# A sorted mixture of experts: routing by halves, rows that carry both results' data, sums on GpSimd, the scan's inputs behind the last block, and base products ahead of the ReLU

## The chip, the core and the metric

The kernel runs on one core of one Trainium2 chip, as one program: TensorE (PE, with its weight loads as PEld), VectorE (DVE), ScalarE (ACT), GpSimd (POOL) and the queue engine SyncE (SP) each run their own list of instructions, and semaphores order them. The metric is the device time of one execution in microseconds; of several executions the median is taken.

## What is computed

The input is 8 sequences of 512 rows of 128 numbers, fp32. Two layers run over them; the second one is made of an MoE feed-forward, a selective scan and the same MoE again:

```python
x = x + 0.5 * adapter_ffn(layernorm(x))     # f1: base + one of 8 adapters a sequence
x = x + attention(layernorm(x))
x = x + 0.5 * adapter_ffn(layernorm(x))     # f2
x = x + 0.5 * moe(layernorm(x))             # MoE 1
x = x + selective_scan(layernorm(x))
x = x + 0.5 * moe(layernorm(x))             # MoE 2
```

The MoE has 8 experts of 128 x 512, and every row goes to two of them:

```python
scores = sigmoid(xf @ gate_w + bias)
top_scores, top_idx = top_k(scores, 2)
top_scores = top_scores / (sum(top_scores, -1) + 1e-06)
hact = gelu(einsum('th,ehi->tei', xf, up_w) + up_b)
eo = einsum('tei,eih->teh', hact, down_w) + down_b
combined = sum of eo[t, e] * 0.1 * w[t, e] over the two chosen e
shared = (gelu(xf @ sw_up + sb_up) @ sw_down + sb_down) * 0.1
out = (shared + combined) / (max|shared + combined| + 1e-06)
```

The adapter feed-forward is `x @ W_base + b_base + relu(x @ Wa_down[i] + ba_down[i]) @ Wa_up[i] + ba_up[i]`, where i is chosen for each sequence.

## The kernel before

**Order of the program.** Set-up, f1 (about 30 to 112 us of the trace), attention (to about 545), f2 (to 652, with the MoE's logits worked into it), MoE 1 (`moe_ffn`, from 652.35), a barrier at 991.2, the scan (to 1285.5), and MoE 2 (to the end at 1583.4).

**Adapter step** (`adapter_ffn`, one step a sequence). PE makes the down product `f_pA` (L437), ACT takes its ReLU into `f_aT` (L486), and PE then does, for each of four tiles, the base product (L446) and the adapter's product (L448) into the same bank `f_pY`. PE waits for the ReLU (`a_ready`) ahead of the first base product.

**The sorted MoE.** The 4096 rows (32 tiles of 128) times two results are sorted by expert, each half of the sequences for itself (4 sequences, 16 tiles, 39 blocks a half, TB = 78 blocks in all). A block is 128 sorted rows of one expert.

- DVE makes the routing in one chain of links over all 32 tiles (L1586 to L1634): two maxima, weights, ranks, places. PE supplies the ranks by two products (L1725, L1727). Most links are 256 wide.
- GpSimd then scatters rows to `sorted_rows` in DRAM by indirect DMAs of one tile and one result each (L1485, 64 an MoE). A row has 130 numbers: 128 of data, the target of the result, and its weight. Since target and weight differ between the two results, `mark` (L1480) writes them anew before each of the four groups of 16 scatters, and waits where the tiles are still being read. The last group of 16 is issued one scatter at a time between the first blocks' results (`put`, L1491, an indirect DMA to `pair_rows`).
- Meanwhile PE, ACT and DVE do the shared expert: for each sequence up products (L1708), a gelu (L1530), down products (L1715), a copy (L1553) and a bias (L1639).
- Then the blocks. PE's order is turn(j+2) (L1738, a transpose of the block's rows `m_xb`), up product (j+1) (L1746), down product (j) (L1755). ACT copies the turned rows (L1537) and takes four gelus (L1544). DVE copies the target (L1684), adds the bias (L1686), multiplies by the weight (L1690). GpSimd puts the block.
- SP's queue for each block: load the rows (L1417, `load_block`, 8 buffers), then load the expert's 256 KB of up weights (L1423, `load_up`, 6 buffers, which waits until the product that read that buffer has ended). SP takes its instructions in order, so what stands behind a wait is held with it.
- In the second half, SP loads the results of the first half back (L1434, 256 KB each, at blocks 11, 18 and 23), and DVE adds them and normalises in five pieces a sequence (L1652 to L1666). The results of the last four sequences follow behind the last block.
- In MoE 1 alone, the scan's first inputs (the *lead*) are worked into the second half by tables of block numbers: PE products (L1950 to L1986, `LEAD_AT`), ACT work, DVE's silu, GpSimd's `inputs_pool` (L1924 to L1942), and stores on SP (L1909, L1917), the stores ahead of the last results' loads.

These lines of the block loop fix what waits for what:

```python
def load_block(j):
    if j >= X_BUFS: sp.wait_ge(s.y_ready, j - X_BUFS + 1)
def load_up(j):
    if j >= U_BUFS: sp.wait_ge(s.bup_done, j - U_BUFS + 1)
```

## Time and profile before

| | us |
|---|---|
| median of 3 executions (lowest to highest) | 1595.42 (1592.18 to 1600.97) |
| the profiled execution, its own time | 1585.43 |
| its span, first to last instruction | 1583.4 |

Busy shares of the span: PE 81%, DVE 61%, ACT 52%, GpSimd 43%; the mean granted TensorE clock is 0.891 of full speed. The page splits the span by engine and by line; the chain of work that ended last goes back through PE (L1755 4%, L1746 4%, L1708 2%). The rows further down are from four views: busy time by stage (one line a stretch: its length, then busy microseconds and instructions of each engine, then the granted clock, the DMA share and GB/s), groups of instructions by line (count, busy time, mean ns, and the idle time of the engine just before them with what ended it), the timeline (start, duration, instruction, with the idle time before it in square brackets), and one line's instructions.

### The profile page before, as it was taken

The numbers are of one execution on the slowest core, as the hardware profiler recorded it, in microseconds if no ns is written. First come the engines' busy times: TensorE is split into PE (matmuls) and PEld (weight loads), VectorE is DVE, ScalarE is ACT, GpSimd is POOL, SyncE is SP. The second block draws the span as 40 slices with busy tenths as digits, with TensorE's granted clock in tenths as the row PEclk, the third lists the DMA queues.
The fourth block names the chain that finished last, engine by engine and source line by source line (L and its number), as shares of the span: only waits on it lengthen the run. The fifth ranks groups of instructions, "written<-read, shape, count | busy, mean of one in ns | idle before, by whom it ended". The sixth has DMA issues, their size and how long they took to land. (4 is left out here: it accounts for less than half of the span.)

```text
span 1583.4 us, 30226 instructions
## 1 busy us (share of the span) xinstructions
PE 1283.3 (81%) x8434; PEld 727.8 (46%) x8434; DVE 966.3 (61%) x2076; ACT 828.5 (52%) x1990; POOL 687.0 (43%) x886
## 2 busy tenths in 40 slices
PE   2886899999999698885789881899998789369993
PEld 1762222222222276553689871122221157258983
DVE  5676788898988177500223646699999940013465
ACT  0220788888888434421356571576675443136662
POOL 4022222322120212474455432688887717555542
PEclk9995899999999799695889896799999979589996
DMA  5940222212220110112457632444444311346774
GB/s 121 205 111 1 71 72 72 70 41 71 80 71 22 19 16 2 53 50 85 123 155 204 203 103 72 143 159 142 146 138 147 109 55 47 103 132 178 221 219 129
DMA packets 161935, 164.76 MB, mean 104 GB/s; under 512 B 31389, under 2 KB 113771, under 8 KB 161800
## 3 DMA queue, kind: packets, MB, share of 16 engines
q1 hardware_dynamic: 150592, 145.92, 32.7%
q0 software_dynamic: 9088, 16.94, 3.1%
q8 instruction: 63, 1.03, 0.3%
q14 instruction: 72, 0.59, 0.1%
q10 hardware_dynamic: 2120, 0.28, 0.1%
HBM read 115.45 MB, written 45.90 MB: 102 GB/s over the span
## 5 line engine op out<-in xcount | busy, mean ns | idle before, releaser
L1192 DVE TENSOR_REDUCE at_nm<-at_mx 128x2 f32<-128x1024 f32 x256 | 303.9, 1220 | 40.3 <-PE at_mx L1035 38.9
L1138 ACT ACTIVATE at_probs<-at_ring 128x512 f32<-128x512 f32 x512 | 269.1, 604 | 47.3 <-PE at_ring L1047 45.8
L1544 ACT ACTIVATE m_hidden<-m_pU,mw_up_b 128x128 f32<-128x128 f32 x624 | 178.9, 372 | 125.2 <-PE m_pU L1746 85.6
L1491 POOL DMA_INDIRECT pair_rows<-m_y,m_y_id x156 | 152.8, 980 | 206.3 <-DVE m_y L1690 124.1
L1755 PE MATMUL m_pD<-m_down_all,m_hidden 128*128 x1248 | 177.7, 288 | 46.1 <-ACT m_hidden L1544 38.1
L1755 PEld LDWEIGHTS m_pD<-m_down_all,m_hidden 128*128 128x128 f32 x1248 | 161.6, 202 | 51.1 <-issue 50.7
L2236 POOL TENSOR_TENSOR ss_hc<-ss_h,ss_c_all 128x512 f32<-128x512 f32 x128 | 162.0, 1273 | 51.6 <-DVE ss_h L2406 44.3
L1746 PE MATMUL m_pU<-m_hidden,m_up_now 128*128 128x128 f32 x1248 | 175.4, 286 | 4.6 <-issue 3.9
L1047 PE MATMUL at_ring<-at_qq,at_kk 51*128 51x512 bf16 x512 | 163.4, 386 | 7.1 <-ACT at_probs L1138 6.0
L1035 PE MATMUL at_mx<-at_kk,at_qq 48*128 48x512 bf16 x512 | 156.1, 399 | 12.8 <-DVE at_nm L1192 8.2
L1746 PEld LDWEIGHTS m_pU<-m_hidden,m_up_now 128*128 128x128 f32 x1248 | 161.8, 202 | 7.3 <-issue 7.3
L2406 DVE TENSOR_TENSOR_SCAN ss_h<-ss_pA,ss_beta 128x512 f32<-128x512 f32 x128 | 155.3, 1215 | 15.3 <-issue 6.2
L1485 POOL DMA_INDIRECT sorted_rows<-mw_rows,m_index x128 | 128.3, 1002 | 58.1 <-issue 37.9
L1686 DVE TENSOR_TENSOR m_yt<-m_pD,mw_down_b 128x128 f32<-128x128 f32 x156 | 45.4, 291 | 162.4 <-PE m_pD L1755 89.5
L1059 PE MATMUL at_po<-at_probs,at_va 128*32 128x512 f32 x1024 | 138.1, 612 | 0.1
L2271 PE MATMUL ss_pY<-ss_hc,ss_total 128*32 128x512 f32 x256 | 126.8, 646 | 13.0 <-POOL ss_hc L2236 13.0
L2371 ACT ACTIVATE ss_pA<-ss_dtb,ss_a_neg 128x512 f32<-128x512 f32 x128 | 87.5, 684 | 45.0 <-DVE ss_h L2406 44.8
L727 POOL CAST at_nmp<-at_nm 128x16 bf16<-128x16 f32 x32 | 6.3, 198 | 228.5 <-DVE at_nm L1192 228.5
L1639 DVE TENSOR_TENSOR m_xT_all<-m_xT_all,m_down_b 128x512 f32<-128x512 f32 x16 | 11.1, 694 | 140.5 <-ACT m_xT_all L1553 99.0
L2427 DVE TENSOR_TENSOR ss_beta<-ss_pX,ss_b_all 128x512 f32<-128x512 f32 x128 | 85.1, 670 | 11.5 <-PE ss_pX L2256 11.4
L1035 PEld LDWEIGHTS at_mx<-at_kk,at_qq 48*128 48x128 bf16 x512 | 33.6, 95 | 124.3 <-DVE at_nm L1192 70.3
L1715 PE MATMUL m_pD<-m_down,m_hidden 128*128 128x128 f32 x512 | 69.8, 290 | 16.1 <-issue 15.8
(314 smaller groups left out, 2017.1 us busy)
## 6 DMA issues: line engine op xcount, KB each, us to landing
m_up_now<-in_L_ffn_up_w_dram SPq DMA_DIRECT2D x156, 256.0 KB
ss_dtb<-ss_dt_rows SPq DMA_DIRECT2D x128, 256.0 KB
sorted_rows<-empty_row SPq DMA_DIRECT2D x2, 5070.0 KB, 40.6
m_xb<-sorted_rows SPq DMA_DIRECT2D x156, 65.0 KB
m_hidden<-pair_rows SPq DMA_DIRECT2D x32, 256.0 KB
at_qq<-q_stack SPq DMA_DIRECT2D x64, 96.0 KB, 2.2
at_kk<-k_stack SPq DMA_DIRECT2D x64, 96.0 KB, 2.3
m_down_all<-in_L_ffn_down_w_dram SPq DMA_DIRECT2D x16, 256.0 KB, 4.3
```

The costliest lines, as they stand in the source:

```text
L1035: last = pe.matmul(mx[parity][:, c, :], qq[rows(parity, STACK), pair, q_at:q_at + P], kk[rows(parity, STACK), pair, :], start=True, stop=True)
L1047: pe.matmul(ring[bank][:, :], kk[rows(h, STACK + 3), h // 2, tile * P:(tile + 1) * P], qq[rows(h, STACK + 3), h // 2, :], start=True, stop ...
L1059: last = pe.matmul(po[VW * h4:VW * (h4 + 1), :], va[:, tile, group * GH + h4, :], probs[:, (slot % 2) * GH + h4, :], start=(tile == 0), st ...
L1138: act.activation(probs[:, (slot % 2) * GH + ORDER[j], :], ring[bank][:, :], ACT.Exp, scale=SCALE).then_inc(s.exp_done, 1)
L1192: dve.tensor_reduce(nm[group % 2][:, 2 * (pair % 2) + parity, 2 * half:2 * half + 2], mx[parity][:, :, :], AX.X, ALU.max, negate=True).the ...
L1485: pool.indirect_dma_start(sorted_rows, bass.IndirectOffsetOnAxis(ap=index[:, k, at_tile:at_tile + 1], axis=0), v.rows[:, at_tile, :], None ...
L1491: pool.indirect_dma_start(pair_rows, bass.IndirectOffsetOnAxis(ap=y_id[j % Y_BUFS][:, :], axis=0), y[j % Y_BUFS][:, :], None, bounds_check ...
L1544: act.activation(hid[j % T_BUFS][:, k, :], pU[j % 2][:, k * P:(k + 1) * P], ACT.Gelu, bias=v.up_b[:, bass.ds(e, 1), k:k + 1].rearrange("p ...
L1746: last = pe.matmul(pU[j % 2][:, k * P:(k + 1) * P], up_now[j % U_BUFS][:, k * P:(k + 1) * P], xT[j % T_BUFS], start=True, stop=True)
L1755: last = pe.matmul(pD[j % 2][:, 0, :], hid[j % T_BUFS][:, k, :], down_all[:, bass.ds(e, 1), k, :].rearrange("i a d -> i (a d)"), start=(k ...
L2236: pool.tensor_tensor(hc[m % HC_RING][:, :], h[m % HC_RING][:, :], c_all[old % 2][:, :], ALU.mult).then_inc(y.hc, 1)
L2406: dve.tensor_tensor_scan(h[m % HC_RING][:, :], pA[m % A_RING][:, :], beta[m % B_RING][:, :], 0.0, ALU.mult, ALU.add).then_inc(y.h, 1)
```

## The change

1. **Adapter step**: the four base products stand ahead of the wait for the ReLU; the four adapter products follow it.
2. **Routing by halves**: the chain runs for 16 tiles (links 128 wide), up to the places, then again for the other 16; the list of blocks is made after both. The ranks of half 0 and half 1 lie in two spare banks and stand on PE at t = 0 and t = 2 of the shared expert.
3. **Rows**: 133 numbers, with the second result's target and weight, the differences to the first result's, and the first expert. The scatters need no `mark`. GpSimd issues 39 scatters before the first put and alternates from there.
4. **DVE per block**: two small links (`pick`) find which result a row is, from the expert of the block.
5. **SP**: four up loads ahead of everything, then load_block(j), load_up(j+4).
6. **Sums**: the results are added on GpSimd for sequences 0 to 3 in the second half, and 5 and 7 behind the last block; 4 and 6 on DVE. The rest of a sequence is normalised in three pieces.
7. **Lead**: PE's, ACT's and DVE's part stands behind the last block, `inputs_pool` on DVE, and its stores behind the loads of the last results.

```diff
                 if old is not None:
-                    pe.wait_ge(s.a_ready, old + 1)
                     pe.wait_ge(s.y_free, old + 1)
                     for c in range(NC):
                         pe.matmul(pY[:, c, :], xT[old % XT_RING][:, c * P:(c + 1) * P], w.wbase[:, :],
-                                  start=True, stop=False)
+                                  start=(c == 0), stop=False, skip_group_check=True)
+                    pe.wait_ge(s.a_ready, old + 1)
+                    for c in range(NC):
...
-RANK_AT = 1
+RANK_AT = (0, 2)
-ROW = D + 2
+ROW = D + 5
+AHEAD = 6
+U_AHEAD = U_BUFS - 2
+ADD_AT = {8: 0, 13: 1, 18: 2, 23: 3}
-LEAD_AT = {14: 3, 19: 4, 22: 5, 25: 6, 28: 7, 36: 8, 38: 9}
-LEAD_POOL_AT = {30: (0, 1), 31: (2,), 32: (3,), 33: (4, 5), 37: (6, 7), 38: (8,)}
...
-            for half in range(HALVES):
-                for k in range(2):
-                    sp.wait_ge(scattered[half][k], 16 * HT)
-                for j in range(HB):
-                    load_block(half * HB + j)
-                    load_up(half * HB + j)
+            for j in range(U_AHEAD):
+                load_up(j)
+            for half in range(2):
+                sp.wait_ge(scattered[half], 16 * 2 * HT[half])
+                for j in range(HB[half]):
+                    load_block(FIRST_BLOCK[half] + j)
+                    if FIRST_BLOCK[half] + j + U_AHEAD < TB:
+                        load_up(FIRST_BLOCK[half] + j + U_AHEAD)
...
+            pool.wait_ge(s.placed, 1)
+            for n in range(2 * HT[0]):
+                scatter(n)
+            pool.wait_ge(s.placed, 2)
+            behind = 2 * HT[0] + AHEAD
+            for n in range(2 * HT[0], behind):
+                scatter(n)
+            for j in range(TB):
+                if behind + j < 2 * NT:
+                    scatter(behind + j)
+                put(j)
+                if j - HB[0] in ADD_AT:
+                    add_results(ADD_AT[j - HB[0]], ADD_AT[j - HB[0]])
...
-                dve.tensor_copy(y_id[j % Y_BUFS][:, :], xb[:, j % X_BUFS, ID:ID + 1])
+                pick.begin(j)
+                pick.link(dve.tensor_tensor(is_first[j % 2][:, :], xb[:, j % X_BUFS, GATE], gate_of[:, j:j + 1], ALU.is_equal))
+                pick.link(dve.scalar_tensor_tensor(out=pair[j % 2][:, :], in0=xb[:, j % X_BUFS, OTHER],
...
-                if lead is not None and j - HB in LEAD_AT:
-                    scan_lead_pe(pe, g, q=ahead, s=lead, t=LEAD_AT[j - HB])
...
+            if lead is not None:
+                for t in range(4, 8):
+                    scan_lead_pe(pe, g, q=ahead, s=lead, t=t)
```

**Where instructions stand now.** SP's queue in MoE 1, before, around the second and third block (the load of a block's rows, the reading of its expert's number, the load of its up weights):

```order
L1423 DMA m1_up_now1<-in_L1_ffn_up_w_dram 128x512
L1417 DMA m1_xb<-sorted_rows0 128x130
L1410 TENSOR_LOAD m1_expert_of
L1410 ISA x2
L1423 ISA
L1423 DMA m1_up_now2<-in_L1_ffn_up_w_dram 128x512
```

The same queue now, from the fourth up load to the second block's rows:

```order
L1442 DMA m1_up_now3<-in_L1_ffn_up_w_dram 128x512
L1436 DMA m1_xb<-sorted_rows0 128x133
L1429 TENSOR_LOAD m1_expert_of
L1429 ISA x2
L1442 ISA
L1442 DMA m1_up_now4<-in_L1_ffn_up_w_dram 128x512
```

Block 2's rows stood ahead of block 2's up load; block 0's rows now stand behind up load 3 and ahead of up load 4, and so on through the loop.

GpSimd in MoE 1, before, from the third mark of its rows to the first blocks' results (a mark and 16 scatters stand twice more ahead of it):

```order
L1480 COPY mw_rows<-mw_idw 128x16x2
L1485 DMA sorted_rows0<-mw_rows,m1_index 9984x130 x16
L1480 COPY mw_rows<-mw_idw 128x16x2
L1485 DMA sorted_rows0<-mw_rows,m1_index 9984x130
L1491 DMA pair_rows0<-m1_y0,m1_y_id0 8192x128
L1485 DMA sorted_rows0<-mw_rows,m1_index 9984x130
L1491 DMA pair_rows0<-m1_y1,m1_y_id1 8192x128
```

GpSimd at the same place now, from the end of the scan's constants:

```order
L1948 MEMSET ss_xT1 128x514
L1948 MEMSET ss_xT2 128x514
L1501 DMA sorted_rows0<-mw_rows,m1_index 9984x133 x39
L1507 DMA pair_rows0<-m1_y0,m1_y_id0 8192x128
L1501 DMA sorted_rows0<-mw_rows,m1_index 9984x133
L1507 DMA pair_rows0<-m1_y1,m1_y_id1 8192x128
```

39 scatters stand in one row where 49 stood in four groups with a mark ahead of each; 25 alternate with results where 15 did.

PE in the second half of MoE 1, before, at one of the blocks with a lead step (`ss_` names are the scan's):

```order
L1755 MATMUL m1_pD0<-m1_down_all,m1_hidden0 128x128
L1738 MATMUL m1_pU3<-identf,m1_xb 128x128
L1957 MATMUL ss_zx<-ss_xT0,ss_diag_k 128x512 x3
L1746 MATMUL m1_pU0<-m1_hidden0,m1_up_now2 128x128 x4
L1410 TENSOR_LOAD m1_expert_of
```

PE now, from the last down product of MoE 1 to its end:

```order
L1806 MATMUL m1_pD1<-m1_down_all,m1_hidden0 128x128
L2005 MATMUL ss_zx<-identf,ss_xn 128x128 x4
L2012 MATMUL ss_zx<-ss_xT0,ss_diag_k 128x512 x3
L2035 MATMUL ss_zy<-ss_us,ss_w_bc 32x512
L2036 MATMUL ss_zy<-ss_us,ss_w_dt 64x512
L2005 MATMUL ss_zx<-identf,ss_xn 128x128 x4
L2041 MATMUL ss_zy<-ss_dt_low,ss_w_dtp 128x512
L2012 MATMUL ss_zx<-ss_xT1,ss_diag_k 128x512 x3
```

The lead's products stood between the blocks' turns and up products; all of them now follow the last block.

## Rows read from the trace of the kernel before

**Rows 1.** Busy time by stage: both MoEs' front, MoE 1's tail.

```profile
core 0: us, PE busy (x) PEld busy (x) DVE busy (x) ACT busy (x) POOL busy (x), PEclk, DMA share, GB/s
652.35:758.50 106.15, 79.36 (x353) 54.08 (x354) 23.67 (x50) 31.08 (x53) 58.90 (x71) 0.76 0.25 73
...
958.00:991.20 33.20, 0.01 (x1) 0.00 (x0) 20.53 (x62) 0.62 (x1) 4.32 (x4) 0.56 0.23 72
...
1285.50:1382.80 97.30, 68.91 (x353) 49.13 (x354) 21.60 (x50) 30.75 (x54) 51.10 (x53) 0.80 0.27 80
```

**Rows 2.** Timeline of PE, one block in MoE 2's second half.

```profile
1447.18 0.27 PE L1738 MATMUL m_pU<-identf,m_xb 128*128 128x128 f32 x1
1447.29 1.06 PE L1746 MATMUL m_pU<-m_hidden,m_up_now 128*128 128x128 f32 x8
...
1449.07 0.27 PE L1738 MATMUL m_pU<-identf,m_xb 128*128 128x128 f32 x1
```

**Rows 3.** Groups by line, PE, whole span: the adapter steps.

```profile
L446 PE MATMUL f_pY<-wbase,f_xT 128*128 128x128 f32 x128 | 28.4, 305 | 8.5 <-ACT f_aT L486 8.5
```

**Rows 4.** Busy time by stage, of L1755 alone (8 instructions a block).

```profile
758.50:811.60 53.10, 20.81 (x121) 18.70 (x120) 0.81 0.48 130
1382.80:1439.75 56.95, 20.90 (x137) 18.54 (x136) 0.88 0.49 135
871.40:958.00 86.60, 36.60 (x248) 33.27 (x248) 0.92 0.49 143
1471.30:1557.90 86.60, 46.80 (x351) 42.32 (x349) 1.00 0.70 207
```

**Rows 5.** Timeline, GpSimd, PE and ACT: the scatters of both MoEs and the shared expert.

```profile
671.46 1.24 POOL L1485 DMA_INDIRECT sorted_rows<-mw_rows,m_index  x1 [7.99 <-DVE m_index L1625]
...
674.79 3.60 PE L1708 MATMUL m_pU<-m_xT_all,m_up 128*128 128x512 f32 x8
...
681.80 3.60 PE L1708 MATMUL m_pU<-m_xT_all,m_up 128*128 128x512 f32 x8
...
689.72 1.53 PE L1708 MATMUL m_pU<-m_xT_all,m_up 128*128 128x512 f32 x3 [0.75 <-issue]
...
741.91 0.59 ACT L1553 COPY m_xT_all<-m_pD 128x512 f32<-128x512 f32 x1 [21.30 <-remote]
...
753.05 0.43 PE L1738 MATMUL m_pU<-identf,m_xb 128*128 128x128 f32 x2 [1.63 <-ACT m_xT_all L1553]
...
1303.68 1.11 POOL L1485 DMA_INDIRECT sorted_rows<-mw_rows,m_index  x1 [8.84 <-DVE m_index L1625]
...
1344.67 0.27 PE L1715 MATMUL m_pD<-m_down,m_hidden 128*128 128x128 f32 x1 [0.23 <-issue]
...
1376.71 0.69 PE L1738 MATMUL m_pU<-identf,m_xb 128*128 128x128 f32 x2 [23.08 <-ACT m_xT_all L1553]
```

**Rows 6.** Timeline of GpSimd: a put right behind a scatter, in MoE 2.

```profile
1386.92 0.97 POOL L1491 DMA_INDIRECT pair_rows<-m_y,m_y_id  x1 [0.30 <-issue]
```

**Rows 7.** Timeline of PE and SP: an up product's end and the loads behind it.

```profile
753.87 1.85 PE L1746 MATMUL m_pU<-m_hidden,m_up_now 128*128 128x128 f32 x8 [0.39 <-ACT m_hidden L1537]
...
755.90 0.34 SPq L1423 DMA_DIRECT2D m_up_now<-in_L_ffn_up_w_dram  x1
756.28 0.43 SPq L1417 DMA_DIRECT2D m_xb<-sorted_rows  x1
```

**Rows 8.** The page's DMA issues: KB each, median us from issue to landing.

```profile
at_qq<-q_stack SPq DMA_DIRECT2D x64, 96.0 KB, 2.2
...
m_down_all<-in_L_ffn_down_w_dram SPq DMA_DIRECT2D x16, 256.0 KB, 4.3
```

**Rows 9.** Timeline of DVE and GpSimd: block weights beside GpSimd's element work, MoE 1.

```profile
942.36 0.29 DVE L1690 TENSOR_SCALAR m_y<-m_yt,m_xb 128x128 f32<-128x128 f32 x1
...
944.28 1.50 DVE L1690 TENSOR_SCALAR m_y<-m_yt,m_xb 128x128 f32<-128x128 f32 x1
...
944.40 1.28 POOL L1924 TENSOR_TENSOR ss_nd<-ss_wm,ss_edt 128x512 f32<-128x512 f32 x1
```

More of the change, by code:

```diff
@@ L1296, with half_mask @@
 EXPERT_LOADS = 16 * E1
+def half_mask(v, half):
+    first = E1 * FIRST_TILE[half]
+    return v.in_half[:, first:first + E1 * HT[half]]
 def make_moe_constants(pool, v):
@@ L1352, in load_shared, with moe_ffn @@
     sp.dma_start(m.down_b[:, :], row_to_all(ins["L1_ffn_sb_down"])).then_inc(into, 16)
-def moe_ffn(nc, g, v, m, ins, dram, sem, tag, ahead=None, lead=None, spare=None, out=None):
+def moe_ffn(nc, g, v, m, ins, dram, sem, tag, spare, ahead=None, lead=None, out=None):
     s = m.s
@@ L1359, in moe_ffn @@
     xT_all, logit, gate_b = m.xT_all, m.logit, m.gate_b
-    scattered = [[sem(f"{tag}_scattered{h}{k}") for k in range(2)] for h in range(HALVES)]
+    scattered = [sem(f"{tag}_scattered{half}") for half in range(2)]
     xb_in = [sem(f"{tag}_xb_in{i}") for i in range(X_BUFS)]
@@ L1564, in _ @@
                     take_turned(j + 2)
-                if lead is not None and j - HB in LEAD_AT:
-                    scan_lead_act(act, g, q=ahead, s=lead, t=LEAD_AT[j - HB])
+            if lead is not None:
+                for t in range(3, 10):
+                    scan_lead_act(act, g, q=ahead, s=lead, t=t)
         @block.vector
@@ new lines, in _ @@
+            for half in range(2):
+                chain.begin(half)
+                choose(half)
+                put_in_place(half)
+                chain.end()
+            listing = Chain(dve, s.list_step, LIST_STEPS)
+            listing.begin(0)
+            for half in range(2):
+                listing.link(dve.tensor_tensor(passed[:, FIRST_BLOCK[half]:FIRST_BLOCK[half + 1], :],
+                                               v.blocks[:, 0:HB[half]].unsqueeze(2).broadcast_to([P, HB[half], E1]),
+                                               end[half][:, :].unsqueeze(1).broadcast_to([P, HB[half], E1]), ALU.is_ge))
@@ L1669, in finish @@
                     last.then_inc(s.x_done, 1)
-                if piece == 4 and out is None:
+                if piece == 2 and out is None:
                     last = take_stats(dve, g, b, s.x_done, b + 1)
@@ L1675, in finish, with add_late @@
                         take_variance(dve, g, lead.var, slice(b, b + 1), 3 * b)
+            def add_late(b, n):
+                tiles = slice(b * NC, (b + 1) * NC)
+                late.begin(n)
+                dve.wait_ge(y_in[b % 2], 32 * (b // 2 + 1))
+                for k in range(2):
+                    last = dve.tensor_tensor(acc[:, tiles, :], acc[:, tiles, :], yb[b % 2][:, k, :, :], ALU.add)
+                    late.link(last)
+                late.end()
+                dve.wait_ge(s.added, b)
+                dve.sem_inc(s.added, 1)
+            pick = Chain(dve, s.pick, 2)
             dve.wait_ge(v.loaded, BIAS_LOADS)
@@ L1770, in _ @@
                     turn(j + 2)
-                if lead is not None and j - HB in LEAD_AT:
-                    scan_lead_pe(pe, g, q=ahead, s=lead, t=LEAD_AT[j - HB])
                 if j + 1 < TB:
@@ L1777, in _ @@
                 e = after
+            if lead is not None:
+                for t in range(4, 8):
+                    scan_lead_pe(pe, g, q=ahead, s=lead, t=t)
 NS = 16
@@ L2487, in macaron @@
                 lead = scan_banks(nc, scan, tiles, "ss")
-                moe_ffn(nc, g, v, m1, ins, (places.sorted[0], places.pairs[0]), sem_once, "m1", ahead=q, lead=lead, spare=lead.zy)
+                moe_ffn(nc, g, v, m1, ins, (places.sorted[0], places.pairs[0]), sem_once, "m1", (lead.zy, lead.zx), ahead=q, lead=lead)
             nc.all_engine_barrier()
```

312 lines of the change are left out of this document (153 added, 159 removed).

## The prediction

> **What bounds the kernel now.** I read the split of the span first. PE is busy for most of it, and the chain that ended last goes back through PE's block products; so a stage is worth what it costs PE to get through it. I then read both MoEs stage by stage. In steady state a block costs PE 1.90 us (1449.07 - 1447.18, [rows 2]), with its two products back to back. 78 blocks at that pace are 148 us. The stage rows show that the MoE is far from that at three places.
>
> First, the front: from the MoE's start to the first block's down product it takes 106.15 us in MoE 1 and 97.30 in MoE 2 [rows 1]. Second, the stretch behind it, where GpSimd alternates scatters and puts: 15.1 blocks in 53.10 us and 17.1 in 56.95 [rows 4]; 1.90 apiece would be 28.7 and 32.5, so 24.4 us are lost in each. Third, the second half of MoE 1: 31 blocks in 86.60 us, where MoE 2 gets through 43.9 in the same time [rows 4]. Between these stages the loop runs at its own pace. The change touches all three, the queue that feeds the loop, and the adapter steps.
>
> **Adapter steps.** The PE waits 8.5 us in all for the ReLU in front of the base products [rows 3]. Four base products take 4 x 0.305 = 1.2 us a step, and need only the rows and the weight. Put ahead of the wait, they cover it: 8.5 over 16 steps is 0.53 us each, and less than 1.2 even if only half of the steps wait. Nothing else waits for them, as their bank's own wait stands ahead of both. If another engine is late next in half of the steps, half of it is lost. I take -7, bounds -4 and -8.5.
>
> **Lead out of the loop.** The second half of MoE 1 loses 86.60 - 31 x 1.90 = 27.7 us; that of MoE 2, which has the same results' loads and sums but no lead, 86.60 - 43.9 x 1.90 = 3.2. The difference, 24.5, goes with the lead: its PE products, its ACT functions between the gelus, and GpSimd's and DVE's part. All leave the loop, and I take -23. What they cost behind the last block is the tail: the stage of 33.20 us in which PE does nothing and DVE works 20.53 [rows 1]. PE's part hides there. DVE gets six products of 128x512, which GpSimd does in 1.28 each [rows 9], so at most 7.7 us, plus stores that now come last; it gives two of four sequences' sums to GpSimd. MoE 2's tail only gains that. I take +2 for both tails together, bounds -3 and +8.
>
> **Front of the MoEs.** The first scatter is issued 19.1 us after the start (671.46 - 652.35, and 18.2 in MoE 2, [rows 1, 5]). Half the width on some 26 links, one wait for PE and a mark less make that about 5.5 us earlier: 13.6. Then, once GpSimd has issued indirect DMAs for a while, the shared expert nearly stops: PE's weight loads and products are spaced by gaps that no engine releases, ACT sits 21.30 us until something remote arrives, which it does at 741.91, when the long run of scatters ends, and in MoE 2 PE then waits 23.08 us for the same ACT copy. The first such gap on PE stands at 689.72 in MoE 1, 18 us after the first scatter; in MoE 2 at 1344.67, 41 us after it [rows 5]. Undisturbed, the shared expert takes about 60 us, an estimate: the fifth sequence's up product is at 681.80, 29.4 us in, and they follow each other by 7.01 (681.80 - 674.79); three more are 21, and the last products with their copies some 10. The first turned block, which waits for its end, is at 753.05 and 1376.71 [rows 5], 100.7 and 91.2 us in, so 40.7 and 31.2 late, out of 52.2 us (to 741.91) and 32.0 of this crawl: 72 of 84, or 0.85 us lost for each.
>
> After: 39 scatters of 1.28 (0.97 and 0.30 idle, [rows 6]) run from 13.6 to 64 after the start, released at 66. The crawl sets in 18 to 41 us after the first, at 31.6 to 54.6, lasts 34 to 11 us, and costs 29 to 9.5. The first down product follows the shared expert by 6 us: at 66 + 9.5 to 66 + 29, that is 75.5 to 95. Against 106 and 97 that is -30.5 to -11 and -21.5 to -2. I take the middle of both, since each MoE showed one end: -33 in sum, bounds -52 and -13.
>
> **Alternating stretch.** 25 scatters stand between puts, where 15 stood. The stretch lost 24.4 us to 15 of them, 1.63 each; ten more are +16.3 in each MoE, +33. The rows' nearest price is their own, so I take it. The lower bound is GpSimd's own pace: a pair is 2 x 1.28 = 2.56, 0.66 over a block, and 25 of them lose 16.5, which would be -8 each. Bounds: -16 and +33. Front and stretch together come to 0.
>
> **SP's queue.** Block j's rows are now requested only behind up load j+3, which waits until block j-3's up product has ended. Before, SP ran some six blocks ahead. An up product ended at 755.72, the load behind it was issued at 755.90 and the next rows at 756.28 [rows 7]: 0.56 from end to request. Then they must land. By PE's order the turn of block j starts 2.78 us after that up product's end (three products of 0.89 and one turn of 0.11: 1447.29 is 0.11 behind the turn and 1.78 ahead of the next, [rows 2]). The loop then holds two blocks in 0.56 + landing + 1.0. No row has the landing of the 67 KB itself: a 96 KB load lands in 2.2 us, a 256 KB one in 4.3 [rows 8]. At 2.2 the loop is 3.76 for two blocks, just under 3.80, and costs nothing. But each such load stands behind a 256 KB load on the same queue; with 2.7 it is 2.13 a block, +0.23. That's the upper bound, as the rows are no 256 KB. I take half, +0.1 for the 104 blocks outside the alternating stretches (2 x 52): +10, bounds 0 and +24. The loads of results of 256 KB at three places of each second half now come right ahead of rows that have little lead. Each can hold the loop by one landing, 4.3 less the 2.2 it would have had: 2.1 and more; I take 3 an MoE, +6, bounds 0 and +16.
>
> The Trainium skill, "DMA: Bandwidth & Descriptors", section "Anatomy of one DMA — SWDGE (gpsimd) path", gives a fixed 2.0 us and a slope per byte for a transfer; for 67 KB that is an estimate of 2.2 us, by which this term would be 0 and the sum lower by 10. It is stated for DMAs from GpSimd's queue; [rows 8] agree at 96 KB, on SP's.
>
> **DVE and GpSimd in the loop.** `pick` adds two links on one or two columns to DVE's three instructions a block (L1690 takes 0.29 of a block's 1.90 us, [rows 2, 9]); they wait on rows, not on PE. The sums of 1.28 on GpSimd slow DVE's weight product beside them, as L1690 shows: 0.29 alone, 1.50 beside a GpSimd product [rows 9]. Eight such sums an MoE lie in different blocks, and `m_pD` and `m_y` have buffers for the delay. I cost both at 0; if every sum reached PE, 16 x 1.2 = 19 us.
>
> The Trainium skill, "SBUF — State Buffer", section "SBUF: two separate sides", says that DVE and GpSimd share one port pair by an exclusive lock, held for a whole instruction. That speaks against moving sums to GpSimd. The trace agrees that one waits (1.50 for 0.29); by that rule as a cost on PE the sum would be up to 19 higher.
>
> **Sum.** -7 - 23 + 2 - 33 + 33 + 10 + 6 = -12. The profiled execution took 1585.43 us, 10 less than the median of 1595.42; the differences are laid on the median. Forecast: 1583.
>
> **Rivals.**
>
> *A, the block stretch keeps GpSimd's pace.* If a pair costs 2.56 rather than 3.53, the stretch gives -16 instead of +33: 1583 - 49 = 1534; with half of it 1558. For: scatter and put are issued 0.30 apart for stretches [rows 6]. Against: the losses were alike in both MoEs.
>
> *B, the long run of scatters, slower.* 39 scatters without a mark in between leave no pause at which late semaphores arrive. If the crawl sets in 8 us after the first scatter, since nothing interrupts it, it lasts from 22 to 66, costs 37, and the first down product comes at 103: -3 and +6 instead of -33 in sum. That gives 1619. It turns the change into a loss once the crawl starts less than about 22 us after the first scatter: 7 us before the middle that I took cost 2 x 6 = 12. At MoE 1's 18 us the time is already 1583 + 2 x 10 = 1603. For: MoE 1's row. Against: MoE 2's 41.
>
> *C, gains and losses cancel.* Rows land in 2.7 us: SP's loop costs 24 instead of 10 and the time is 1597. For: the queue order. Against: 2.2 for 96 KB.
>
> **How the numbers follow.** The forecast, 1570 to 1587: 0.37. A, 1534 to 1570: 0.13. C, within 0.5% (1587 to 1603, about what a measurement of this kernel can tell from no change): 0.20. B, above 1603: 0.30. Faster 0.50, same 0.20, slower 0.30. The range takes in most of A's half-way case and B to its price, and leaves out about 0.1 on either side: 1545 to 1618.
>
> **What would show it.** Adapter: no PE wait for `f_aT`. Lead: as many down products in MoE 1's second half as in MoE 2's. Front: the first down product 76 to 95 us after the MoE's start, with ACT's long remote wait ending once. Stretch: 3.5 us a block until the 25th. SP: a steady block above 1.9, with PE or ACT waiting at the turn (L1738's line). The forecast is wrong if the first down product comes later than 97 us, if the stretch runs at 2.6, or if the steady block is above 2.1.

## The result, and the profile after

The changed kernel takes 1669.03 us (median of ten runs, 1662.70 to 1673.63) against 1593.14 for the kernel before beside it (1589.09 to 1600.97): a ratio of 1.0469, interval 1.0444 to 1.0493. It is slower by 76 us. The prediction was 1583 with a range to 1618; both the direction and the range were wrong.

The profiled execution after took 1679.18 us (span 1677.4), that of before 1585.43. The first lies above all ten of its runs and the second below all ten, so the two profiles differ by 94 us where the medians differ by 76; stage differences below add up to the former. The MoE's start is DVE's first routing instruction; the other marks are the ends of the down products of blocks 0, 26 and 77 on PE's timeline.

| stage | before, us | after, us | difference |
|---|---|---|---|
| launch to MoE 1's start | 652.35 | 642.2 | -10.2 |
| MoE 1: start to block 0 | 106.15 | 109.4 | +3.3 |
| block 0 to block 26 | 74.3 | 91.2 | +16.9 |
| block 26 to block 77 | 125.2 | 133.1 | +7.9 |
| MoE 1's last block to MoE 2's start | 327.5 | 339.1 | +11.6 |
| MoE 2: start to block 0 | 97.3 | 109.1 | +11.8 |
| block 0 to block 26 | 74.0 | 86.7 | +12.7 |
| block 26 to block 77 | 101.0 | 137.9 | +36.9 |
| MoE 2's last block to the end | 25.5 | 28.7 | +3.2 |

These are four of the stages of after as windows (columns as in [rows 1]: length, then PE, PEld, DVE, ACT and POOL busy, granted clock, DMA share, GB/s):

```profile
642.18:751.60 109.42, 72.51 (x355) 50.70 (x355) 29.83 (x92) 32.43 (x54) 48.01 (x57) 0.77 0.22 63
...
842.80:975.90 133.10, 109.02 (x857) 103.27 (x857) 78.73 (x321) 69.04 (x253) 62.96 (x65) 0.95 0.52 150
...
1315.00:1424.10 109.10, 71.97 (x355) 51.54 (x355) 28.36 (x92) 31.84 (x54) 38.57 (x39) 0.77 0.22 64
1510.80:1648.70 137.90, 111.48 (x858) 105.58 (x857) 72.32 (x287) 69.08 (x253) 61.34 (x60) 0.91 0.54 154
```

PE is not the limit of any of them: in the front it is busy 72.51 of 109.42 us, in MoE 2's last 51 blocks 111.48 of 137.90. The question is what it waits for in each.

**The front.** GpSimd's timeline of after has the first scatter 14.0 us after the MoE's start, and the last of MoE 1's first 39 at 705.64, both as forecast:

```profile
656.22 1.25 POOL L1501 DMA_INDIRECT sorted_rows<-mw_rows,m_index  x1 [4.04 <-DVE m_index L1650]
...
705.64 0.97 POOL L1501 DMA_INDIRECT sorted_rows<-mw_rows,m_index  x1 [0.30 <-issue]
```

PE's timeline of the shared expert beside it, and the first turned block:

```profile
667.77 1.72 PE L1766 MATMUL m_pD<-m_down,m_hidden 128*128 128x128 f32 x11
669.85 0.27 PE L1766 MATMUL m_pD<-m_down,m_hidden 128*128 128x128 f32 x1 [0.35 <-issue]
...
704.43 0.37 PE L1766 MATMUL m_pD<-m_down,m_hidden 128*128 128x128 f32 x1 [3.13 <-issue]
...
710.75 0.55 PE L1766 MATMUL m_pD<-m_down,m_hidden 128*128 128x128 f32 x1 [0.36 <-issue]
711.44 5.84 PE L1759 MATMUL m_pU<-m_xT_all,m_up 128*128 128x512 f32 x8
...
747.07 0.43 PE L1789 MATMUL m_pU<-identf,m_xb 128*128 128x128 f32 x2 [1.62 <-ACT m_xT_all L1574]
```

And PE's busy time, clock and DMA share in the three pieces of that front:

```profile
642.18:669.85 27.67, 27.20 (x117) 0.90 0.34 100
669.85:710.75 40.90, 7.05 (x19) 0.52 0.29 85
710.75:751.60 40.85, 38.26 (x220) 0.94 0.06 16
```

The crawl of [rows 5] (PE's instructions come singly, with gaps that no engine releases) begins at 669.85, 13.6 us after the first scatter, and ends at 710.75, five after the last. Within it PE gets 7.05 us of work done in 40.90; before and behind it PE is busy nearly all the time. In MoE 2 the first scatter is at 1327.27 and the first gap at 1342.32, 15 us later.

**Blocks 27 to 77.** The turn's group after (count, busy time, mean ns, then PE's idle time in front of it and what ended it):

```profile
L1789 PE MATMUL m_pU<-identf,m_xb 128*128 128x128 f32 x156 | 49.8, 322 | 58.7 <-DMA m_xb<-sorted_rows 45.4 <-issue 8.3 <-ACT m_xT_all L1574 3.0
```

PE stands 45.4 us in front of turns for the block's rows, 13.7 and 20.0 of them in the last 51 blocks of the two MoEs; before, that line waited for nothing but the shared expert's last copies. SP's queue and PE side by side show the loop (SP's rows, then PE's; start, us, engine):

```profile
868.82 0.34 SPq L1442 DMA_DIRECT2D m_up_now<-in_L_ffn_up_w_dram  x1
869.20 0.43 SPq L1436 DMA_DIRECT2D m_xb<-sorted_rows  x1
...
873.98 0.34 SPq L1442 DMA_DIRECT2D m_up_now<-in_L_ffn_up_w_dram  x1
874.36 0.43 SPq L1436 DMA_DIRECT2D m_xb<-sorted_rows  x1
...
878.32 0.34 SPq L1442 DMA_DIRECT2D m_up_now<-in_L_ffn_up_w_dram  x1
...
892.46 0.34 SPq L1442 DMA_DIRECT2D m_up_now<-in_L_ffn_up_w_dram  x1
893.77 1.70 SPq L1453 DMA_DIRECT2D m_hidden<-pair_rows  x4
895.51 0.43 SPq L1436 DMA_DIRECT2D m_xb<-sorted_rows  x1
...
902.66 0.35 SPq L1442 DMA_DIRECT2D m_up_now<-in_L_ffn_up_w_dram  x1
```

```profile
867.81 0.83 PE L1797 MATMUL m_pU<-m_hidden,m_up_now 128*128 128x128 f32 x6
...
872.57 0.33 PE L1789 MATMUL m_pU<-identf,m_xb 128*128 128x128 f32 x1 [1.08 <-DMA m_xb<-sorted_rows]
872.74 1.06 PE L1797 MATMUL m_pU<-m_hidden,m_up_now 128*128 128x128 f32 x8
...
876.91 0.33 PE L1789 MATMUL m_pU<-identf,m_xb 128*128 128x128 f32 x1 [0.32 <-DMA m_xb<-sorted_rows]
```

An up product ends at 868.64 (867.81 + 0.83), rows are requested at 869.20, their turn starts at 872.57, and its up product ends at 873.80, which lets the next pair out at 873.98. That is 0.56 + 3.37 + 1.23 = 5.16 us for two blocks. The next round is 0.56 + 2.55 + 1.23 = 4.34. Two blocks at 1.90 would be 3.80. Over the 32 turns behind block 26 that waited so, request to turn took 2.44 to 4.85 us, 2.85 in the median. Where the loads of results stand in the queue, two blocks take 10.20 us (892.46 to 902.66).

### The profile page after: what moved, and what is told of

It reads as the page before. It is cut to its first block and busy times, and to the rows that moved or that the text cites. A ratio compares the mean times of both kernels' runs of the same rounds, so it can differ in the third digit from the quotient of the medians.

```text
span 1677.4 us, 30619 instructions
## 1 busy us (share of the span) xinstructions
PE 1316.1 (78%) x8442; PEld 743.3 (44%) x8442; DVE 1044.2 (62%) x2450; ACT 834.3 (50%) x1988; POOL 704.2 (42%) x896
## 5 line engine op out<-in xcount | busy, mean ns | idle before, releaser
L1806 PE MATMUL m_pD<-m_down_all,m_hidden 128*128 x1248 | 185.2, 296 | 45.0 <-ACT m_hidden L1565 38.0
L1806 PEld LDWEIGHTS m_pD<-m_down_all,m_hidden 128*128 128x128 f32 x1248 | 167.6, 209 | 51.3 <-issue 51.3
L1036 PE MATMUL at_mx<-at_kk,at_qq 48*128 48x512 bf16 x512 | 157.3, 402 | 12.7 <-DVE at_nm L1193 8.0
L2461 DVE TENSOR_TENSOR_SCAN ss_h<-ss_pA,ss_beta 128x512 f32<-128x512 f32 x128 | 155.1, 1214 | 13.6 <-issue 6.1
L1501 POOL DMA_INDIRECT sorted_rows<-mw_rows,m_index x128 | 126.0, 984 | 60.7 <-issue 36.6
L2326 PE MATMUL ss_pY<-ss_hc,ss_total 128*32 128x512 f32 x256 | 128.0, 650 | 12.0 <-POOL ss_hc L2291 11.8
L1766 PE MATMUL m_pD<-m_down,m_hidden 128*128 128x128 f32 x512 | 71.0, 285 | 69.2 <-issue 69.1
L1766 PEld LDWEIGHTS m_pD<-m_down,m_hidden 128*128 128x128 f32 x512 | 67.0, 201 | 78.8 <-issue 78.7
L2482 DVE TENSOR_TENSOR ss_beta<-ss_pX,ss_b_all 128x512 f32<-128x512 f32 x128 | 85.2, 670 | 18.1 <-PE ss_pX L2311 18.1
```

Source lines behind the costliest of these rows:

```text
L1036: last = pe.matmul(mx[parity][:, c, :], qq[rows(parity, STACK), pair, q_at:q_at + P], kk[rows(parity, STACK), pair, :], start=True, stop=True)
L1766: last = pe.matmul(pD[t % 2][:, c, :], hidden[t % 2][:, k, c * P:(c + 1) * P], m.down[:, k, :], start=(k == 0), stop=(k == NI - 1))
L1806: last = pe.matmul(pD[j % 2][:, 0, :], hid[j % T_BUFS][:, k, :], down_all[:, bass.ds(e, 1), k, :].rearrange("i a d -> i (a d)"), start=(k ...
L2461: dve.tensor_tensor_scan(h[m % HC_RING][:, :], pA[m % A_RING][:, :], beta[m % B_RING][:, :], 0.0, ALU.mult, ALU.add).then_inc(y.h, 1)
```

## The experiments

All ratios are to the kernel before on the same chip. Parts of the change were undone, or done alone in the kernel before; then the scatters' pauses and spacing were tried by themselves. Theory "crawl": the unbroken run of scatters stops the shared expert, and the front is lost there. Its rival "queue": SP's order alone makes the kernel slower. A third says that the lead or the base products cost something.

**e1_queue**: after with the SP order of before.

```diff
-            for j in range(U_AHEAD):
-                load_up(j)
...
-                    if FIRST_BLOCK[half] + j + U_AHEAD < TB:
-                        load_up(FIRST_BLOCK[half] + j + U_AHEAD)
+                    load_up(FIRST_BLOCK[half] + j)
```

> The changed kernel with one part undone: SP again loads block j's rows and then its own up weights, with no up loads ahead of the scatters. Theory queue (rows requested behind an up load that waits for block j-3's product): blocks 27 to 77 took 137.9 us in MoE 2 after the change and 101.0 before, and the lead-free loop of MoE 1 should take some 27 us less than the 133 it took; so about 64 us less than the changed kernel, 1595 to 1615 us, and no wait of PE for the rows at L1789. Rival (the loop is held by DMA traffic or by the wider rows, and the wait at the turn would only move to another line): 1655 us or more. The front of both MoEs stays as it is in both theories, first down product about 109 us after the MoE's start.

1624.63 us, ratio 1.0241 (1.0213 to 1.0269), where after has 1.0469: 36 us back, not the 64 expected, but far from the rival. The turn no longer waits for rows, and MoE 1's last 51 blocks take 116.4 us instead of 133.1, MoE 2's 112.9 instead of 137.9. The first down products still come 105.6 and 107.6 us after the starts, where after has 109.4 and 109.1. So the queue is half of the loss, and the front is nearly all of another kind.

**e5_ahead3**: after, with three up loads ahead of the rows (`U_AHEAD = 3`, where it was `U_BUFS - 2`, that is 4), so that a block's rows wait for a product one block earlier.

> The changed kernel with three up loads ahead instead of four: block j's rows then stand behind the wait for block j-4's product, not j-3's, and everything else is as changed. Theory lookahead (the rows lose because two blocks must hold 0.56 us, the landing and a product): one block more of time, 1.9 us, is more than any wait seen at the turn (up to 1.4), so the waits for the rows go and it gains as much as the old order of the queue did, some 37 us from the changed kernel: 1618 to 1632 us. Rival (it is the place behind a 256 KB load in the queue that makes the rows late, whatever the lookahead): 1645 us or more.

1639.77 us, 1.0352 (1.0317 to 1.0387). The turn's group there:

```profile
L1789 PE MATMUL m_pU<-identf,m_xb 128*128 128x128 f32 x156 | 44.9, 290 | 12.8 <-DMA m_xb<-sorted_rows 9.1 <-ACT m_xT_all L1574 3.0 <-ACT m_hidden L1565 0.7
```

45.4 us of waiting for rows became 9.1. That is 18.5 us by the ratios, half of what the old order gives and less than expected; how far rows run ahead of loads is shown to be a cause. In the traces the last 51 blocks take 120.1 and 115.7 us, 35 less than in after, where e1 gives 42. What e1 gains beyond it was not taken apart; results' loads ahead of rows with little lead are a candidate.

**e2_pauses**: after; GpSimd waits for a scatter's landing behind every eighth one, and in the alternating stretch at every fourth block.

```diff
+            def land(n):
+                half = n // (2 * HT[0])
+                pool.wait_ge(scattered[half], 16 * (n + 1 - half * 2 * HT[0]))
...
                 scatter(n)
+                if n % 8 == 8 - 1:
+                    land(n)
```

> The changed kernel with GpSimd waiting, after each eighth scatter, until it has landed, and in the alternating stretch after each fourth block. Theory run (the shared expert stalls when GpSimd issues indirect DMAs for more than some 13 us without a pause): runs of 8 x 1.28 = 10 us with pauses of 2 us, so the shared expert ends about 60 us after the start, the first down product comes at 70 to 80 us instead of 109, minus 60 to 75 us in both MoEs together; the six waits in the alternating stretch cost up to 2 us each, up to 24; 1595 to 1635 us. Rival (the stall follows from the number of scatters, not from an unbroken run): the front stays at 105 us or more and the pauses add to it: 1665 to 1690 us.

1596.69 us, 1.0058 (1.0028 to 1.0087): 65 us back, against after. GpSimd's timeline shows a pause, and PE's group of the shared expert's down products (busy, mean ns, idle before them) shows that nothing stopped it; in after the same group (L1766) sat idle for 69.2 us:

```profile
667.96 0.97 POOL L1501 DMA_INDIRECT sorted_rows<-mw_rows,m_index  x1 [0.30 <-issue]
672.34 0.97 POOL L1501 DMA_INDIRECT sorted_rows<-mw_rows,m_index  x1 [3.41 <-DMA sorted_rows<-mw_rows,m_index]
```

```profile
L1776 PE MATMUL m_pD<-m_down,m_hidden 128*128 128x128 f32 x512 | 59.5, 275 | 0.0
```

The first down products come at 74.3 and 72.6 us. The blocks of half 0 gain little (89.3 and 83.9 us to block 26).

**e14_before_pauses**: the kernel before, with a wait for the landing behind each eighth scatter.

```diff
+                    if t % 8 == 7:
+                        pool.wait_ge(scattered[half][k], 16 * (t + 1))
```

> The kernel before with nothing of the change, but a wait for the landing after each eighth scatter of its first three groups. Theory run: the stall of the shared expert goes here too: the first down product at 75 to 85 us instead of 106 and 97; 35 to 55 us less in all: 1530 to 1552 us. Rival (the stall is a matter of the change's rows and order): no gain, and up to 8 us for the waits: 1585 to 1595 us.

1564.09 us, 0.9895 (0.9861 to 0.9930), less of a gain than expected. The first down products move from 106.15 and 97.3 to 78.6 and 76.8, 48 us, but the next 26 blocks take 86.9 and 88.2 instead of 74.3 and 74.0, and give 27 of it back: the disturbance that the shared expert no longer meets is met by the blocks. The crawl was a cost of the kernel before as well. How it broke there, in GpSimd's and PE's timelines of before (the last two lines are from MoE 2):

```profile
693.94 0.21 POOL L1480 COPY mw_rows<-mw_idw 128x32 f32<-128x32 f32 x1 [1.45 <-DMA sorted_rows<-mw_rows,m_index]
...
695.19 3.73 PE L1715 MATMUL m_pD<-m_down,m_hidden 128*128 128x128 f32 x32
...
703.54 0.59 PE L1715 MATMUL m_pD<-m_down,m_hidden 128*128 128x128 f32 x3 [0.18 <-issue]
...
715.40 0.23 POOL L1480 COPY mw_rows<-mw_idw 128x32 f32<-128x32 f32 x1
...
1326.84 0.21 POOL L1480 COPY mw_rows<-mw_idw 128x32 f32<-128x32 f32 x1 [1.53 <-DMA sorted_rows<-mw_rows,m_index]
1327.83 1.34 POOL L1485 DMA_INDIRECT sorted_rows<-mw_rows,m_index  x1 [0.78 <-POOL mw_rows L1480]
```

After 16 scatters GpSimd waited for their landing and rewrote the marks; PE recovered about a microsecond later and crawled again 9.6 us on (703.54 - 693.94). The next mark, at 715.40, had no landing to wait for, and the crawl went on through it: the wait frees PE, not the mark. In MoE 2 the first 16 scatters passed without a gap on PE; the gap at 1344.67 [rows 5] belongs to the second run, which began at 1327.83, 17 us before it. The change removed these waits with the marks.

**e11_p16**: as e7 below, with the landing awaited behind every 16th scatter.

> As the run with all scatters first, but with a wait for the landing after each sixteenth scatter instead of each eighth: unbroken runs of 20 us. Theory run (the shared expert stalls after some 13 us of unbroken indirect DMAs, and comes free at a pause): each run stalls it for some 7 us, three or four times, so the first down product comes at 85 to 105 us instead of 74: 1570 to 1600 us. Rival (any slower mean rate helps, an unbroken run is not the point): the mean spacing is 1.42 us against 1.55, so the front is 80 us or less and the time within 10 us of 1552.

1574.50 us, 0.9964 (0.9931 to 0.9997): inside the time expected, but not by the front expected. Sixteen in a row are too many: the first down products are at 129.1 and 117.3 us, later than in after. GpSimd's and PE's timelines around the first pause:

```profile
676.42 0.97 POOL L1498 DMA_INDIRECT sorted_rows<-mw_rows,m_index  x1 [0.30 <-issue]
679.49 0.97 POOL L1498 DMA_INDIRECT sorted_rows<-mw_rows,m_index  x1 [2.10 <-DMA sorted_rows<-mw_rows,m_index]
...
680.44 6.06 PE L1764 MATMUL m_pU<-m_xT_all,m_up 128*128 128x512 f32 x8
686.34 2.44 PE L1771 MATMUL m_pD<-m_down,m_hidden 128*128 128x128 f32 x19
689.69 0.27 PE L1771 MATMUL m_pD<-m_down,m_hidden 128*128 128x128 f32 x1 [0.92 <-issue]
```

The 16th scatter, issued in the middle of the crawl, has landed 3.07 us later (679.49 - 676.42); in e2, with no crawl, the 24th took 3.21. So it isn't a growing queue of the scatters' own data. PE recovers in the pause and crawls again 10.2 us after it. Yet the blocks behind run at 1.90 us (49.3 us for 26), with no scatter left beside them, and so the kernel is still no slower than before.

**e15_paced and e16_unpaced**: one pair that differs only in a write of 8 columns, waited for by GpSimd behind each scatter; nothing waits for a landing. Both have the old SP order, the sums on DVE and `AHEAD = 12`.

```diff
+                pool.memset(idle[:, :], 0.0).then_inc(idled, 1)
+                pool.wait_ge(idled, n + 1)
```

> The changed kernel with the old order of SP's queue, the sums on DVE, 44 scatters ahead of the first result instead of 39, and after every scatter a clear of a very small tile on GpSimd with a wait for itself; no wait for a landing. The scatters are spaced by some 1.8 us instead of 1.28. Theory pace (other engines are held when indirect DMAs are issued 0.30 us apart, and not when they are spaced): no gaps on PE in the shared expert, first down product at some 76 us; in the alternating stretch a pair takes 3.1 us and neither PE nor ACT is held longer than the block's own waits: 1480 to 1515 us. Rival (in the block stretch the loss is of another kind, since the pauses left it there): the front as said, but the first 26 blocks take 85 us as before: 1540 to 1560 us.

> The same kernel as the paced one without the small clears: the scatters are 1.28 us apart again, all else alike. Theory pace: the gaps of PE are back and the shared expert ends 40 us late; with five more scatters ahead than the changed kernel the first down product is at 110 to 115 us: 1610 to 1625 us, some 110 us more than the paced one. Rival (the pace is not it): within 30 us of the paced one.

1556.83 us (0.9817, 0.9785 to 0.9848) with the spacing, 1617.05 (1.0208, 1.0176 to 1.0240) without: 60 us for the spacing alone, where 110 were expected. GpSimd and PE with it:

```profile
661.30 0.96 POOL L1500 DMA_INDIRECT sorted_rows<-mw_rows,m_index  x1 [0.80 <-POOL m_idle L1526]
...
663.16 0.98 POOL L1500 DMA_INDIRECT sorted_rows<-mw_rows,m_index  x1 [0.78 <-issue]
...
674.47 3.60 PE L1757 MATMUL m_pU<-m_xT_all,m_up 128*128 128x512 f32 x8
...
681.48 3.60 PE L1757 MATMUL m_pU<-m_xT_all,m_up 128*128 128x512 f32 x8
```

and without it:

```profile
659.69 0.97 POOL L1498 DMA_INDIRECT sorted_rows<-mw_rows,m_index  x1 [0.30 <-issue]
660.97 0.97 POOL L1498 DMA_INDIRECT sorted_rows<-mw_rows,m_index  x1 [0.30 <-issue]
...
671.19 0.36 PE L1756 MATMUL m_pD<-m_down,m_hidden 128*128 128x128 f32 x1 [1.05 <-issue]
```

At 1.86 us from scatter to scatter PE's rows have no gap; at 1.28 the crawl is there. The first down products come at 85.3 and 84.1 us instead of 112.7 and 114.4; they then wait for the slower scatters' rows. MoE 1's blocks up to block 26 take 63.8 us with the spacing and 80.4 without, so it is the same disturbance in the alternating stretch.

These two stages gain 93 us in both MoEs together, but blocks 27 to 77 give 38 back: 129.0 and 127.3 us with the spacing, 111.5 and 106.4 without. Behind its last spaced scatter GpSimd, late with the blocks' results, issued 12 puts 1.28 us apart from 803.94 on, and PE and ACT were held again:

```profile
812.90 2.05 PE L1795 MATMUL m_pU<-m_hidden,m_up_now 128*128 128x128 f32 x8 [3.44 <-issue]
...
820.47 1.14 ACT L1566 ACTIVATE m_hidden<-m_pU,mw_up_b 128x128 f32<-128x128 f32 x4 [7.67 <-remote]
```

That block took 14.5 us instead of 1.9. So it is not a matter of scatters alone: a tight row of puts was followed by such a hold as well.

**e13_filler**: spacing of 2.08 us by a larger write, old SP order, all scatters ahead of the puts (`AHEAD = 32`).

> As the run with all scatters first, but instead of waiting for landings GpSimd clears a small tile of its own after each scatter (about 0.3 us and a wait for itself), so the scatters are spaced by about 1.6 us without a pause for any DMA. Theory rate (the stall comes from the rate of indirect DMAs): the front is near 74 us, and the time within 15 us of 1552. Theory pause (what was held comes free only when GpSimd has nothing under way): the front is at 95 us or more, 1590 us or more.

1610.41 us, 1.0189 (1.0153 to 1.0224). The shared expert is undisturbed, as the theory of the rate said, yet the kernel is slower than before: scatters now take so long that PE waits 50.6 us for rows in the two MoEs (first down products at 91.6 and 92.1 us), and behind 13 blocks 34.5 and 33.4 us for result buffers, since every put stands behind the last scatter.

**e12_p4**: landings awaited behind every fourth scatter, otherwise as e10.

> As the kernel with all parts undone or mended (old queue order, sums on DVE, all scatters first), but with a wait after each fourth scatter instead of each eighth. Theory run: the front keeps its 74 us, as no stall is left there; the first 11 blocks, which took 60 us beside the scatters where 21 would do, come faster if their loss is the same stall at a smaller scale, but the scatters end some 16 us later: 1525 to 1550 us. Rival (the blocks' loss is the mere number of transfers and waits for GpSimd): the blocks wait longer for their results' buffers: 1555 to 1575 us.

1574.64 us, 0.9944 (0.9920 to 0.9968), the rival's range. Same limit, milder: PE waits 18.1 and 15.6 us for buffers at block 14.

**e3_base**: the kernel before, with only the base products put ahead of the ReLU.

```diff
-                    pe.wait_ge(s.a_ready, old + 1)
                     pe.wait_ge(s.y_free, old + 1)
                     for c in range(NC):
                         pe.matmul(pY[:, c, :], xT[...], w.wbase[:, :], ...)
+                    pe.wait_ge(s.a_ready, old + 1)
+                    for c in range(NC):
                         last = pe.matmul(pY[:, c, :], aT[1 - par][...], ...)
```

> The kernel before with one part of the change alone: the four base products ahead of the wait for the ReLU. MoE 1 starts 10.2 us earlier in the changed kernel's trace; if that is this part, 1581 to 1586 us, with the start of MoE 1 at about 642. Rival (the earlier start has another cause, or what the adapters gain is lost behind them): 1590 us or more.

1574.06 us, 0.9914 (0.9883 to 0.9945): 13.6 us faster by the ratio, more than expected. The wait of [rows 3] is gone:

```profile
L445 PE MATMUL f_pY<-wbase,f_xT 128*128 128x128 f32 x128 | 20.2, 305 | 0.0
```

**e4_lead**: the kernel before, with only the lead moved behind the last block.

```diff
-                if lead is not None and j - HB in LEAD_AT:
-                    scan_lead_pe(pe, g, q=ahead, s=lead, t=LEAD_AT[j - HB])
...
+            if lead is not None:
+                for t in range(4, 8):
+                    scan_lead_pe(pe, g, q=ahead, s=lead, t=t)
...
+                for n in (1, 2, 3, 4, 6, 8):
+                    inputs_pool(dve, lead, 0, n)
```

> The kernel before with one part of the change alone: the scan's first inputs (PE, ACT, DVE; the products on DVE) behind the last block, stores behind the last results' loads. Theory lead: the second half of MoE 1 takes some 24 us less, as in MoE 2, and the stretch from the last block to MoE 2's start 10 to 12 us more, as in the changed kernel: 1577 to 1584 us. Rival (the second half of MoE 1 is slow for another reason, such as DVE's normalising): the loop keeps its time and the tail is added, 1600 to 1606 us.

1573.70 us, 0.9908 (0.9880 to 0.9936). MoE 1's last 51 blocks, and the tail behind them, as windows:

```profile
830.60:934.50 103.90, 98.79 (x858) 96.42 (x856) 54.89 (x227) 67.34 (x255) 53.86 (x58) 1.00 0.67 193
934.50:975.00 40.50, 12.12 (x26) 4.01 (x26) 23.65 (x69) 14.63 (x24) 1.71 (x2) 0.67 0.22 68
```

103.9 us for 125.2: -21.3, as the term said. The stretch up to MoE 2 gets 16.7 us longer (344.2 for 327.5). This profiled execution was the slowest of four, 7 us above their median; in after and e1, which have the same tail, the stretch takes 339.1 and 334.6. The tail's rows on DVE and SP in this kernel:

```profile
965.08 7.62 SPq L1918 DMA_DIRECT2D ss_stack<-ss_parts  x12
...
966.46 0.69 DVE L1943 TENSOR_TENSOR ss_parts<-ss_rest,ss_parts 128x512 bf16<-128x512 f32 x1 [0.69 <-ACT ss_parts L2058]
975.12 0.20 DVE L104 TENSOR_TENSOR mean<-bn 128x24 f32<-128x24 f32 x1 [7.96 <-PEq L2492]
```

The six inputs come behind the last sequence's finish, and then twelve stores take 7.62 us while DVE sits 7.96.

**e6_sums, e7_all_first, e10_best**: e6 is e1 with the sums back on DVE; e7 is e1 with `AHEAD = 32` and the landing awaited behind every eighth scatter; e10 is e7 with the sums on DVE.

```diff
-AHEAD = 6
+AHEAD = 32
...
                 if piece == 0:
+                    add_late(b, b)
                     norm.begin(b)
-                    dve.wait_ge(s.added, b + 1)
```

> The changed kernel with the old order of SP's queue (as the run before that was 37 us faster) and all sums of results on DVE again, at the head of each sequence's normalising. Theory port (GpSimd's sums hold DVE's block work and its own puts): blocks 27 to 77 of MoE 2 took 112.8 us with the old queue, 101.0 before the change; the difference goes in both MoEs: 1598 to 1608 us. Rival (the results' loads, one or more blocks earlier than before, hold the rows): it stays at 1618 us or more.

> The changed kernel with the old order of SP's queue, all 64 scatters ahead of the first result, and a wait for the landing after each eighth. Theory run: the first down product at 73 us instead of 107, as the pauses alone gave; and the first 26 blocks in 50 to 65 us instead of 87, since no scatter alternates with a result: 1515 to 1540 us. Rival (the number of scatters is the cost, and it only moves): the blocks wait for GpSimd's results, the first 26 blocks take 85 us and more: 1555 us or more.

> The kernel of the run above (old order of SP's queue, all scatters first with pauses) with the sums of results on DVE too. If the parts add up: 20 us less than that run, 1495 to 1520 us. Rival (DVE's sums delay the block work as much as GpSimd's did): within 5 us of that run.

e6: 1617.64 us, 1.0207 (1.0172 to 1.0243), some 5 less than e1, with intervals that overlap. e7: 1551.60, 0.9804 (0.9757 to 0.9850). e10: 1545.15, 0.9756 (0.9722 to 0.9790), 6.5 less than e7 and faster than both kernels. All three stay above what their theories said. In e10 the first down products come at 74.3 and 72.8 us, then 26 blocks take 87.1 and 84.7, and the last 51 take 111.5 and 106.5. e7's first 26 take 87.1 and 85.1, as its rival had it: putting all scatters first only moved that loss. In both, the first eleven blocks are still held, ACT being late for PE (in e10 the down products at 722.68 and 730.98 wait 2.77 and 4.25 us for it), until the last scatter is out; e15 did these 26 blocks in 63.8.

## Why the prediction was wrong, step by step

- **Front, -33: wrong, +15.1.** The step that failed is the onset of the crawl, taken in the middle between MoE 1's 18 us and MoE 2's 41. Measured were 13.6 and 15, from which the text's own formula gives rival B: crawl from 27.2 to about 66, 0.85 a microsecond, 33 us, first down product at 99. Measured are 109: the crawl lasted 40.9 us instead of 38.8, and each of them cost 1.04 instead of 0.85 (the shared expert's last down product ended 103.2 us in, against 60.7 undisturbed in e2, which is the 60 that the prediction took).
- What had been misread: the 18 and 41 were not a spread of one quantity. The 41 holds a first run of 16 without a crawl and a landing wait, and the rate of 0.85 holds the recovery behind such a wait in MoE 1. Rival B named the mechanism ("no pause"), and was given 0.30; what pauses is the landing wait, not the mark. e2, e14 and the pair e15/e16 show that pauses or spacing remove the crawl.
- That the removed waits account for all of the front's loss is not shown. The onset in a first run moved from 18 us or none to 13.6 to 15.0 before either kernel had paused, and e11, with a wait behind each 16th, crawls at 13.6 too. e1 and e6 keep the early onset without the up loads ahead and without GpSimd's sums; the wider rows, or the routing beside the scatters, were not tried.
- **Stretch, +33: right in size.** +16.9 and +12.7. In MoE 1, 8.9 us of it are waits for rows, so SP's queue has a part; in e1, without that, it is +12.6 and +13.8. e15 shows that the loss is the spacing again, not GpSimd's pace. The price of 1.63 for each scatter was not tested by itself.
- **SP's queue, +10, and results' loads, +6: mis-sized.** e1 gives 36 us for both. The formula (0.56 + landing + product part) holds row by row; its terms were too small. The landing is 2.55 and 3.37 in the two rounds shown, against 2.2 from [rows 8] and 2.7 as the upper bound, and the product part is 1.23, not 1.0: the up product starts 0.17 behind the turn (872.74 - 872.57) and takes 1.06 to its end, where its spacing of 0.89 had been taken. With 2.96, the mean of the two, it is 2.37 a block, 0.47 over the pace, 49 us over 104 blocks: more than the 36, as not every block waits. A landing taken from a 96 KB load of another stage was the wrong row for one behind a 256 KB load on its queue.
- The Trainium skill, "DMA: Bandwidth & Descriptors", section "Anatomy of one DMA — SWDGE (gpsimd) path", had given 2.2 us for that landing as an estimate, by which the term would have been 0. The measured 2.55 to 3.37 decide. That the load ahead makes the difference is likely, but no run took it away by itself.
- **Lead, -23 + 2: the gain right, the tail mis-sized.** e4: -21.3 in the blocks, +16.7 up to MoE 2 (+11.6 in after), net -14.6 by the ratio. The step that failed took 7.7 us for DVE's products and nothing for what comes behind: the inputs wait for the last finish, and the stores of 7.6 us then stand alone in front of the next scan.
- **Adapters, -7: right in kind.** e3 gave -13.6 by the ratio; 7.7 lie ahead of MoE 1 (644.7 for 652.35). The 128 instructions of [rows 3] are eight a step, not four; the cover is 1.2 us all the same (20.2 us busy in e3 over 16 steps).
- **Sums and pick, 0: a term set to nothing that is not nothing.** Sums cost 5 to 6.5 us (e6 against e1, e10 against e7), inside the bound of 19. The Trainium skill, "SBUF — State Buffer", section "SBUF: two separate sides", spoke against moving them; the runs agree in sign, at a third of that bound, and do not tell the lock from other causes. Some 18 us more lie in blocks 27 to 77: in e6, with the old queue order and the sums on DVE, they take 112.9 and 109.7 us, where e4 (lead out) takes 103.9 in MoE 1 and before 101.0 in MoE 2. What is left of the change there is `pick`, with DVE busy 76.4 and 73.1 us against 54.9 and 49.9, the wider rows, and the new places of loading and normalising; no run took these apart.

Front and stretch as read in after hold some of SP's queue, which e1 counts too; in e1 they are +9.7 and +26.4. So the parts add up to 9.7 + 26.4 + 36.2 + 5.4 + 17.7 - 14.6 - 13.6 = +67. The medians differ by 76. Some 9 us are not assigned; some terms are of profiles and others of medians, and no run tells them apart further.

**What stays open** is what a run of scatters takes from PE and ACT. Known is that a landing wait frees them within about a microsecond, that spacing keeps the shared expert free of it, and that the scatters' own data lands on time; which resource it is, and what sets the onset, no run showed.

## What to carry to other kernels

When a change removes waits from a long run of GpSimd's indirect DMAs, ask what these pauses did for the other engines, and keep or replace them: spacing by a small write was worth 60 us here, though a tight row of puts behind it gave part of the gain back. Two onsets that differ in a trace are two histories, and each has to be explained before their middle is used. A queue's lookahead is worth its landing as measured behind the loads that will stand ahead of it.

## What the runs showed of the hardware

- In this kernel's scatters 1.28 us apart, 13.6 to 15.0 us into the run in all twelve fronts of after, e1, e5, e6, e11 and e16, PE gets one or a few instructions per 0.7 to 3 us and ACT waits on something remote. In before it came at 18 us in MoE 1's first run and not at all in MoE 2's first 16. After a landing wait it came again 9.6 us (before) and 10.2 us (e11) later. At 1.86 apart it does not happen in e15's 44 scatters.
- While it lasts, the granted clock of that stretch is 0.52 of full in the mean, close to the lower of its two levels (1.2 of 2.4 GHz), with PE busy 7.05 of 40.90 us; the first up product after it takes 5.84 us instead of 3.60.
- The queue of the scatters was busy for 14.0% of the stretch from 656 to 712, in after.
